# Graph attention on one core: an input stage run octet by octet with the scores first, and the first octet's edges packed in units of 1024 sources

**Trace summary.** One profiled execution on the slowest core, in us unless ns is written; L12 is line 12 of the kernel. 1 busy time (PEld: TensorE's weight loads), 2 busy tenths in 40 slices (PEclk: granted clock), 3 DMA queues, 4 the chain that ended last, 5 costly groups with the idle time before them and its releaser, 6 DMA issues. The chain is left out here.

```text
span 2733.7 us, 114829 instructions
## 1 busy us (share of the span) xinstructions
PE 2570.9 (94%) x49985; PEld 2055.2 (75%) x49985; DVE 2113.6 (77%) x7506; ACT 1537.4 (56%) x1622; POOL 155.6 (6%) x269
## 2 busy tenths in 40 slices
PE   4659999999999999999999999599999999999999
PEld 4559999999999999999999999455444445544444
DVE  5768989989899899899899899776555555555554
ACT  3468989989899899899899899221000000000000
POOL 1101101001101111011101000000000000000000
PEclk9779999999999999999999999799999999999999
DMA  7967656666666666676567212200000000000000
GB/s 115 152 143 125 100 95 103 100 113 96 102 110 101 100 109 96 93 124 91 90 115 109 56 48 63 97 1 1 1 0 0 0 0 1 1 31 31 0 31 15
DMA packets 79298, 188.62 MB, mean 69 GB/s; under 512 B 8544, under 2 KB 17760, under 8 KB 79200
## 3 DMA queue, kind: packets, MB, share of 16 engines
q0 software_dynamic: 36864, 67.13, 25.8%
q1 hardware_dynamic: 42336, 120.41, 13.5%
HBM read 371.66 MB, written 17.17 MB: 142 GB/s over the span
## 5 line engine op out<-in xcount | busy, mean ns | idle before, releaser
L577 ACT ACTIVATE MK<-SN,TB 128x1024 fp8e5<-128x1024 f32 x1328 | 1388.3, 1146 | 23.7 <-DMA SN<-srow 23.7
L512 PE MATMUL acc<-XR,MK 128*128 128x66 f16 x32768 | 1044.7, 195 | 14.7 <-DVE MK L644 13.9
L512 PEld LDWEIGHTS acc<-XR,MK 128*128 128x128 fp8e5 x32768 | 1031.0, 98 | 17.8 <-issue 17.8
L815 PE MATMUL sum<-ED,HS 128*128 128x512 fp8e5 x4096 | 890.2, 379 | 1.1 <-DVE ED L975 1.1
L975 DVE TENSOR_SCALAR ED<-PK 128x128 uint16 (+1 forms) x4096 | 462.0, 189 | 397.2 <-PE sum L815 397.0
L815 PEld LDWEIGHTS sum<-ED,HS 128*128 128x128 f16 x4096 | 400.8, 98 | 479.3 <-issue 4.7
L638 DVE TENSOR_TENSOR MK<-MK,AU 128x2048 uint16<-128x2048 uint16 x512 | 624.4, 1220 | 40.7 <-ACT MK L577 36.5
L623 DVE TENSOR_SCALAR MK<-SN,NT 128x1024 fp8e5<-128x1024 f32 x720 | 520.5, 747 | 11.7 <-DMA SN<-srow 11.7
L512 PE MATMUL acc<-XR,AU 128*128 128x99 f16 x8192 | 401.3, 211 | 22.9 <-DMA XR<-xs 16.1
L512 PEld LDWEIGHTS acc<-XR,AU 128*128 128x128 fp8e5 x8192 | 385.4, 99 | 28.9 <-issue 21.9
L117 POOL DMA_DIRECT2D CA<-in_adj x256 | 153.5, 604 | 1327.9 <-PE PKP L132 1320.8
(11 more groups left out here) (117 smaller groups left out, 612.5 us busy)
## 6 DMA issues: line engine op xcount, KB each, us to landing
XR<-xs SPq DMA_DIRECT2D x128, 528.0 KB, 3.7
CA<-in_adj POOLq DMA_DIRECT2D x256, 256.0 KB, 10.0
SN<-srow SPq DMA_DIRECT2D x8, 2048.0 KB, 14.0
xs<-X SPq DMA_DIRECT2D x4, 2112.0 KB, 15.2
PK<-in_x SPq DMA_DIRECT2D x8, 512.0 KB, 11.1
XG<-in_x SPq DMA_DIRECT2D x8, 512.0 KB, 6.0
x<-XG SPq DMA_DIRECT2D x8, 512.0 KB, 6.7
H1T<-x SPq DMA_DIRECT2D x8, 512.0 KB, 6.7
```

The source lines that it names most:

```text
L512: return pe.matmul(acc[:, bank, col:col + rhs.free_size()], lhs, rhs, start=False, stop=False, skip_group_check=True)
L577: c = act.activation(MK[:, n % MASKS, h, :], SN[:, g % 2, h, :], ACT.Relu, bias=TB[:, n, h:h + 1], scale=BIG, saturate=False)
L815: mm = pe.matmul(acc[m][:], HS[:, n, part, :], edges, start=(opens and n == 0 and part == 0), stop=(n == NB - 1 and part == 1), skip_group ...
```

**Timings so far.**

- time, median of three runs: 2737.15 us (2737.13 to 2738.98)
- profiled execution, own time: 2735.62 us
- its span: 2733.7 us
- granted TensorE clock, mean: 0.977 of full speed
- busy: PE, weight load, DVE, ACT, POOL: 2570.9, 2055.2, 2113.6, 1537.4, 155.6 us
- packing matmuls (L132), all 64 row tiles: 148.1 us busy, 4096 matmuls
- adjacency loads (L117): 256 loads of 256 KB, 10.0 us from issue to landing

**Reference program.**

```
h = relu(layernorm(x))                      # x: 8192 x 128, adj: 8192 x 8192 (int32, about 0.1% ones)
h = einsum('ni,hid->hnd', h, W)             # 4 heads of 32
s_dst = einsum('hnd,hd->hn', h, a[:, :32])
s_src = einsum('hnd,hd->hn', h, a[:, 32:])
energy = leaky_relu(s_src[:, :, None] + s_dst[:, None, :], 0.2)
energy = where(adj > 0, energy, -9e15)
x = x + concat_heads(softmax(energy) @ h)
h = relu(layernorm(x))
for w_self, w_neigh in two layers:
    h = relu(h @ w_self.T + (adj @ h) @ w_neigh.T)
return x + h
```

**Patch.** In the input stage the weights are loaded right behind the first octet of x. Moments, scales, normalised rows and turns go octet by octet. The turned rows stay in SBUF (HT), and a narrow matmul makes the scores alone; the projection to features comes after the exponentials, and VectorE multiplies it by them straight from PSUM. The bound of the features comes from the weights, and the mean from one column sum, for which TensorE takes four more one-column matmuls per turn. X becomes a ring of 32 blocks. Scores for octet 0 (SN) and the first two groups of features (XR) are loaded before the input stage ends.

Of the first octet's edges only three units (8 row tiles x 1024 sources, 8 loads of 128 KB each) are packed in the input stage, with row tile 0 of the second octet loaded behind them; the other five units are loaded, packed (64 matmuls each) and kept in the first five turns of the attention stage, beside one row tile of the second octet in each turn. Removed lines are mostly left out below.

```diff
--- before.py
+++ after.py
...
+FIRST_UNITS = 3
+UNIT_KEEP_AT = {TURN * (o - FIRST_UNITS + 1) + CHUNK - 1: o for o in range(FIRST_UNITS, PLANES)}
...
+        self.CB = ctx.enter_context(nc.sbuf_tensor("CB", [P, PLANES, UW], F8))
...
         self.pk_ready = sem("pk_ready")
...
+            pool.sem_inc(self.loads_waited, 1)
+            pool.dma_start(self.CA[:, c, :], self.strips[PLANES + T, c]).then_inc(self.strip_in[c], 16)
...
+    def load_unit(self, pool, o):
+        for t in range(PLANES):
+            if o > 0:
+                pool.wait_ge(self.units_packed, (o - 1) * PLANES + t + 1)
+                pool.sem_inc(self.loads_waited, 1)
+            pool.dma_start(self.CB[:, t, :], self.units[t, o]).then_inc(self.unit_in[t], 16)
...
+    def pack(self, pe, T, o, kept):
...
+            pe.wait_ge(self.pk_ready, kept)
...
+    def pack_unit(self, pe, o, kept):
+        words = self.PKP[:].rearrange("p n w -> p (n w)").rearrange("p (b w) -> p b w", b=PLANES)
+        for t in range(PLANES):
+            pe.wait_ge(self.unit_in[t], o * 16 + 16)
+            if t == 0:
+                pe.wait_ge(self.pk_ready, kept)
+            pe.sem_inc(self.pack_waited, 1)
+            columns = self.CB[:, t, :].rearrange("p (q b) -> p b q", b=PLANES)
+            for b in range(PLANES):
+                mm = pe.matmul(words[:, b, 8 * t:8 * t + 8], columns[:, b, :], self.PW[:], start=True, stop=True)
+            mm.then_inc(self.units_packed, 1)
...
+    def keep_unit(self, act, o):
+        act.wait_ge(self.units_packed, PLANES * o + PLANES)
+        act.copy(self.PK[:, 0, PLANES * o:PLANES * o + PLANES, :].rearrange("p b w -> p (b w)"),
+                 self.PKP[:].rearrange("p n w -> p (n w)")).then_inc(self.pk_ready, 1)
...
+        FULL = space[:, NB * D:NB * D + 4 * PLANES * HEADS * HC].rearrange("p (s i q c) -> p s i q c", s=2, i=2, c=HC)
+        X = sb("X", [P, RING, 2, HEADS, 2 * HC], F16)
+        HT = sb("HT", [P, N], F32)
...
+                if u == 0:
+                    sp.dma_start(ID[:], ident).then_inc(w_in, 16)
+                    sp.dma_start(WF[:], W.rearrange("h i d -> i h d")).then_inc(w_in, 16)
+                    sp.dma_start(packing.PW[:], packing.packw).then_inc(packing.weights_in, 16)
+                    sp.wait_ge(w_mem, 1)
+                    for s in range(2):
+                        for h in range(HEADS):
+                            sp.dma_start(ABL[HD * h:HD * h + HD, HEADS * s + h:HEADS * s + h + 1],
+                                         a[h, HD * s:HD * s + HD, :]).then_inc(w_in, 16)
...
+            sp.wait_ge(sr_out, 32)
+            sp.dma_start(SN[:, 0], srow_dram[:, 0:GW].unsqueeze(0).broadcast_to([P, HEADS, GW])).then_inc(s_in[0], 16)
+            for k in range(4):
+                sp.wait_ge(lo_done, 4 * k + 4)
...
+                             X[:, k % 2 * 16:k % 2 * 16 + 16].rearrange("p (m n) i h x -> p m (n i h x)", n=CHUNK)).then_inc(xs_out[k % 2], 16)
+                if k == 1:
+                    sp.wait_ge(xs_out[0], 16)
+                    for m in range(2):
+                        sp.dma_start(XR[:, m * CHUNK:m * CHUNK + CHUNK].rearrange("p n i h x -> p (n i h x)"),
+                                     xs_dram[m]).then_inc(xr_in[m], 16)
+            sp.wait_ge(xs_out[0], 32)
+            sp.wait_ge(xs_out[1], 32)
...
+            def turn(v):
+                pe.wait_ge(h_ready, v + 1)
+                if v >= 2:
+                    pe.wait_ge(ht_ready, v - 1)
                 for k in range(4):
-                    mm = pe.transpose(PT[:, s, k * P:(k + 1) * P], HB[:, s, k, :], ID[:])
+                    pe.matmul(PP[:, 3, 0:1], HB[:, v % 2, k, :], ONES[:, 0:1], start=(v == 0 and k == 0),
+                              stop=(v == 15 and k == 3), skip_group_check=True)
+                for k in range(4):
+                    mm = pe.transpose(PT[:, v % 2, k * P:(k + 1) * P], HB[:, v % 2, k, :], ID[:])
...
+            def score(v):
+                pe.wait_ge(ht_ready, v + 1)
                 for k in range(4):
-                    mm = pe.matmul(PP[:, 2 * s + k // 2, (k % 2) * PC:(k % 2) * PC + PC],
-                                   HT[:, s, k * P:(k + 1) * P], WC[:], start=True, stop=True)
+                    mm = pe.matmul(PS[:, 4 * v + k, :], HT[:, 512 * v + k * P:512 * v + k * P + P], WA[:], start=True, stop=True)
+                mm.then_inc(scored, 1)
+            def project(e):
+                if e == 1:
+                    pe.wait_ge(sum_ready, 1)
+                elif e >= 2:
+                    pe.wait_ge(full, 2 * e - 2)
+                for b in range(PLANES):
+                    mm = pe.matmul(PP[:, e % 2 * 2 + b // 4, b % 4 * P:b % 4 * P + P],
+                                   HT[:, (8 * e + b) * P:(8 * e + b) * P + P], WF[:].rearrange("p h d -> p (h d)"),
+                                   start=True, stop=True)
                 mm.then_inc(projected, 1)
-            pe.sem_inc(turned, 2)
-            pe.sem_inc(projected, 2)
...
+            for v in range(16):
+                turn(v)
+                if v > 0:
+                    score(v - 1)
+            score(15)
+            project(0)
+            project(1)
             pe.wait_ge(s_gathered, 1)
             for half in range(2):
-                t = pe.transpose(PR[:, half, :], SG[:, 32 * half:32 * half + 32, :].rearrange("p q h -> p (q h)"), ID[:])
+                t = pe.transpose(PT[:, 0, half * P:half * P + P], SG[:, 32 * half:32 * half + 32, :].rearrange("p q h -> p (q h)"), ID[:])
             t.then_inc(srows_ps, 1)
-            pe.wait_ge(hf_ready, 2 * 16 + 3)
-            for qb in range(NB):
...
+            pe.wait_ge(sum_ready, 2)
+            pe.matmul(PT[:, 1, 0:D], SH[:], WF[:].rearrange("p h d -> p (h d)"), start=True, stop=True).then_inc(mean_ps, 1)
+            pe.wait_ge(packing.weights_in, 16)
+            packing.pack_unit(pe, 0, 1)
+            for e in range(2, 8):
+                project(e)
+                if e == 4:
+                    packing.pack_unit(pe, 1, 2)
+            packing.pack_unit(pe, 2, 3)
...
+            for u in range(OCT):
+                o = slice(PLANES * u, PLANES * u + PLANES)
+                act.wait_ge(moments, PLANES * u + PLANES)
+                act.activation(RS[:, o], MV[:, o, 1], ACT.Sqrt, bias=EPSC[:]).then_inc(std, 1)
+                act.wait_ge(norm_ready, 2 * u + 2)
+                for v in (2 * u, 2 * u + 1):
...
+                        qb = 4 * v + k
+                        a_ = act.activation(HB[:, v % 2, k, :], XQ[:, qb, :], ACT.Relu, bias=NM[:, qb:qb + 1], scale=RS[:, qb:qb + 1])
                     a_.then_inc(h_ready, 1)
...
+            packing.keep_unit(act, 0)
+            for e in range(8):
+                act.wait_ge(full, 2 * e + 2)
+                if e >= 4:
+                    act.wait_ge(xs_out[e // 2 % 2], 16)
+                for c in range(2):
+                    act.copy(X[:, e % 4 * 8:e % 4 * 8 + 8, 0, :, c * HC:(c + 1) * HC],
+                             FULL[:, e % 2, c].rearrange("p (n h) c -> p n h c", h=HEADS)).then_inc(hi_done, 1)
+                if e == 2:
+                    act.wait_ge(row_args, 2)
+                    for c in range(2):
+                        act.activation(AB[:].rearrange("p q (h c) -> p q h c", c=2)[:, :, :, c], Y[:, c], ACT.Exp)
+                if e == 5:
+                    packing.keep_unit(act, 1)
+            packing.keep_unit(act, 2)
...
+            pool.wait_ge(x_in[5], 16)
+            packing.load_unit(pool, 0)
+            pool.wait_ge(maxima, 1)
+            pool.wait_ge(feature_bound, 1)
             pool.partition_all_reduce(GM[:], MX[:], P, RMAX).then_inc(all_max, 1)
-            for T in range(5, 8):
-                packing.load_tile(pool, T)
+            packing.load_unit(pool, 1)
+            packing.load_unit(pool, 2)
+            packing.load_tile(pool, 0)
...
+            def scales_of(u):
+                o = slice(PLANES * u, PLANES * u + PLANES)
+                dve.wait_ge(std, u + 1)
+                dve.reciprocal(RS[:, o], RS[:, o]).then_inc(norm_ready, 1)
+                dve.wait_ge(norm_ready, 2 * u + 1)
+                dve.scalar_tensor_tensor(NM[:, o], MV[:, o, 0], -1.0, RS[:, o], ALU.mult, ALU.mult).then_inc(norm_ready, 1)
+            def turned_rows(v):
+                dve.wait_ge(turned, v + 1)
+                dve.tensor_copy(HT[:, 512 * v:512 * v + 512], PT[:, v % 2, :]).then_inc(ht_ready, 1)
+            def features(e):
+                if e >= 2:
+                    dve.wait_ge(lo_done, 2 * e - 2)
+                dve.wait_ge(projected, e + 1)
+                rows = PP[:, e % 2 * 2:e % 2 * 2 + 2, :].rearrange("p k (q d) -> p (k q) d", d=HD)
+                factor = EB[:, :, 8 * e:8 * e + 8, :].rearrange("p c n h -> p c (n h)")
+                dve.tensor_tensor(FULL[:, e % 2, :, :, 0:HD], rows.unsqueeze(1).broadcast_to([P, 2, 8 * HEADS, HD]),
```

(218 more changed lines are left out.)

77 lines of the change are left out of this document (9 added, 68 removed).

**Predicted.** TensorE was taken to wait mostly for the input stage until the first masked matmul, then to be the limit itself. A gain of 47 us, less 11.4 and about 3 paid back, gave -33 us: 2704 us, between 2688 and 2722.

**After the run.** The kernel needs nearly the same time, 0.32% more.

The changed kernel takes 2746.89 us (median of 7 runs, 2742.78 to 2748.65) against 2737.15 before: ratio 1.0032, 95% interval 1.0022 to 1.0042. It is slower by about 9.7 us, where 33 us less had been forecast. The span of the profiled execution went from 2733.7 to 2743.6 us.

A forecast was written before the change was run, and what follows sets the result against it.

The forecast's parts named there:

- The first masked matmul: End of the input stage: the first masked matmul comes at 121 us instead of 168.35, a gain of 47.
- the pace of the score loop: Input stage, features to scores: ScalarE sets the pace, 4.8 us an octet, 38 us for 8 octets against 57.
- The premise that TensorE mostly waits in the input stage: Until the first masked matmul at 168.35 us TensorE mostly waits, so the input stage's loss is gained in full.
- the forecast pace: Score loop: 4.8 us per octet, from ScalarE's 3.1 us for eight blocks plus the square root and two hand-overs.
- features: Start of the input stage: with weights no longer behind all of x, features begin near 15 us instead of 28.83.
- scores to scaling: Input stage, after the scores: the exponentials no longer stand behind packing and take 7 us instead of 12.
- stage end to first masked matmul: After the last store: with scores and features there already, the first masked matmul follows in 8 us against 21.3.
- The end of the stores: End of the input stage: scaling 41 us, last store 8, and 4 for stores sharing DMA engines with unit loads.
- The payback: First octet of attention: 11.4 us for packing five units and about 3 for ScalarE's five more copies.
- The other side that was named: First five attention turns: units each 9 us late, TensorE stands 45 us, time 2749; slower overall had chance 0.03.

**Why the prediction was wrong.**

The kernel became slower by 9.7 us because its input stage gave back 9.1 us only, and the attention stage cost 18.7 us more. The main cause is the work that the change adds to TensorE in its score loop, above all the 64 column sums: with one left of them (its mean is then incomplete) the same kernel took 2720.78 us instead of 2746.89, and was faster than before (2737.45 in those runs). The first masked matmul came at 159.24 us where 121 had been forecast, 38.2 us late; the score loop alone took 31.8 us more than forecast.

- **The step that failed: the pace of the score loop.** The prediction took ScalarE as the pacemaker, 4.8 us for an octet and 38 us in all, and gave no price to what the change adds on TensorE. Measured are 69.8 us from the first features to the gathered scores, with TensorE busy in 68.0 of them. A turn of 512 nodes takes 4.16 us, two turns an octet. The premise that TensorE mostly waits in the input stage was already wrong in the kernel before: between first features and scores it was busy 41.88 of 57.14 us (stretch, us, then PE, PEld, DVE, ACT and POOL, granted clock, DMA share, GB/s):

```profile
28.83:85.97 57.14, 41.88 (x448) 38.69 (x448) 32.40 (x56) 27.41 (x68) 8.48 (x16) 0.85 0.75 66
```

  The groups of matmuls of the changed kernel between 10 and 78 us (line, engine, out<-in, count | busy us, mean ns | idle before) are the sums (L269), the scores (L278) and the transposes (L272):

```profile
L269 PE MATMUL PP<-ONES,HB 128*128 128x1 f32 x128 | 29.4, 351 | 2.7 <-ACT HB L336 2.7
L278 PE MATMUL PS<-WA,HT 128*128 128x8 f32 x127 | 27.2, 344 | 0.0
L272 PE MATMUL PT<-ID,HB 128*128 128x128 f32 x64 | 17.5, 429 | 0.0
```

  Each of these records brings 128 x 128 new f32 weights, and the loads follow each other without a gap: 20 of them make a turn, 0.21 us each. How long a load took went with TensorE's clock and hardly with the columns streamed. Here are twice 8 loads for the projection with 140 columns in the kernel before, in the timeline, and below them the granted clock (behind us, PE and PEld): once the higher of its two levels (1.00, 2.4 GHz) and once the lower (0.50, 1.2 GHz):

```profile
38.15 1.01 PEld L237 LDWEIGHTS PP<-WC,HT 128*128 128x128 f32 x8 [0.76 <-issue]
...
74.70 1.95 PEld L237 LDWEIGHTS PP<-WC,HT 128*128 128x128 f32 x8
...
38.00:39.10 1.10, 0.95 (x8) 0.95 (x8) 1.00 1.08 108
74.60:76.50 1.90, 1.58 (x7) 1.80 (x8) 0.50 0.80 80
```

  And here is the changed kernel: 8 loads for one-column sums in the loop, then the projections (128 columns) behind it, before its first clock record and from there on; that record begins at 81.94 us with 1.00:

```profile
47.40 1.83 PEld L269 LDWEIGHTS PP<-ONES,HB 128*128 128x128 f32 x8
...
78.23 3.53 PEld L287 LDWEIGHTS PP<-WF,HT 128*128 128x128 f32 x16
...
81.85 1.80 PEld L287 LDWEIGHTS PP<-WF,HT 128*128 128x128 f32 x15
```

  At the same level a load for one column took nearly as long as one for 140 (8 in 1.83 us against 1.95), so narrowing the projection to 8 columns saved TensorE little and the one-column sums cost as much again. And by the pace of its loads the whole loop ran at the lower level, though the view of busy times prints a clock of 1.00 there, where the trace has no record: the same projection's loads go twice as fast from 81.94 us on. The Trainium skill has a formula for a weight load in "TensorE: Matmul & The Clock Gate", section "LDWEIGHTS (loading the stationary operand)": the number of weight columns over 1.2, in ns, whatever the contraction dimension, which for 128 columns is an estimate of 107 ns. The trace comes near it where the clock is granted in full, 15 f32 loads in 1.80 us; at the lower level, 16 in 3.53, it does not, and the measurement decides.

  The prediction had no term for the clock either. At the pace of the last row, 0.12 us a load, the 20 loads of a turn would take about 2.4 us and an octet 4.8 instead of 8.32, sums included (an estimate from these rows). So the sums were as dear as 26.1 us at the lower level of the clock; what they would cost at the higher one, and what in the loop kept the level low, no run here tests.

- **Without the sums the forecast pace was met by luck.** With one sum left, ScalarE started an octet every 4.91 us (forecast 4.8) and the loop took 43.6 us (forecast 38). But TensorE was busy in all 4.91 us of such an octet and ScalarE in 3.49: the pacemaker was still TensorE. The other forecast terms were near or too high: features from 9.95 us (forecast 15), scores to scaling 8.5 (7), stage end to first masked matmul 6.5 (8).

- **The end of the stores was mis-sized.** The prediction had 41 us of scaling, 8 for the last store and 4 for shared DMA engines; measured are 45.9 and 18.6. The DMA share is 1.06 through the scaling. Row tile 0 of the second octet, whose load nobody in the stage waits for, stood among the stores: loaded after the stage, the end of the stores fell from 18.6 to 8.6 us and the kernel took 2740.30 us.

- **The payback was right in sum and wrong in part.** Forecast were 14.4 us in the first octet, 11.4 for the units and 3 for ScalarE; measured 14.5, the sum being right by luck. Turns 1 to 4 with a unit take 26.1 us against 24.1, so five units cost about 10. Of the rest no wait of TensorE is put down to ScalarE: 1.2 us are waits for VectorE's masks in the first turn, and TensorE stands 5.3 us for its own instructions ("issue") in this octet, against 3.0 before. Such stalls come in the first pass through a new copy of the loop, and the change writes the loop over the first seven octets as three loops. Written so in the kernel before, with nothing else changed, it cost 5.8 us by itself, and made octet 1 take 200.9 us instead of 197.0. The prediction took octet 1 as untouched; it lost 4.2 us.

- **The other side that was named did not come.** The prediction feared units that arrive late in the attention stage. TensorE waits for no unit's transfer there; the loss was in the input stage and in the loop copies.

With one column sum, and row tile 0 loaded after the stage, the first masked matmul came at 122.14 us (forecast 121) and the kernel took 2714.11 us. The 32.8 us between that and the changed kernel are these two causes, and within the noise they add (26.1 and 6.6). That 122.14 is so near 121 is in part luck: the loop is still 5.6 us longer than forecast, and the features begin 5 us earlier. Of the remaining 10 us to the forecast 2704, 1.1 are there at the first masked matmul, and octets 0 and 1 take 212.5 and 200.4 us, about 8 more than the forecast had for them. If the loop copies cost here what they cost in the kernel before, they are about 6 of these (an estimate).

**What to carry to other kernels.**

Before a reduction is handed to a "free" engine, ask what sets that engine's pace: on TensorE an f32 matmul with new weights cost nearly as much with 1 column as with 140 at the same clock level, and 64 of them on the critical path were worth 26 us. Ask also at which of its two levels the engine will run, and read that from the pace of its instructions where the trace has no clock record. When a stage is re-ordered, price the busy time of every engine in the new loop, not only of the one that waited before. Hold loads that nobody waits for yet out of a stretch whose stores set the end, and count a copied loop body as a cost.

**What the runs showed of the hardware.**

- An f32 matmul of the program (not a transpose) shows as two matmul records with two weight loads (64 sums, 128 records). In the score loop, at the lower level, a load took 0.21 us; 63 sums of a single column fewer saved 26.1 us, 0.41 us each.
- TensorE was busy 68.0 of 69.8 us with transposes and with f32 matmuls of 1 and 8 columns, and its loads kept the pace of the lower level (1.2 GHz) throughout. The first clock record, 1.00 (2.4 GHz), begins at 81.94 us, during the projections of 128 columns that followed. With one sum left the first record begins at 57.52 us, again behind the loop.
- The first pass through a new copy of a loop body of TensorE costs about 4 us here: stalls of 1.75 and 2.44 us, then 1.26 and 2.41 us, in the kernel before with its loop split in three, which took 5.8 us longer in all. The change also splits it, from one loop to three over the first seven octets.
- Row tile 0's 1 MB, loaded beside the last stores of a stage with a DMA share of 1.06 in its scaling, put the stage's end off by 10 us, and 6.6 us of it reached the time.
